# Relational attention: logits by head, a segment softmax with one carry, and a ranking that reads PSUM

**Profiler page.** One profiled execution on the slowest core, in us unless ns is written; L12 is line 12 of the kernel. 1 busy time (PEld: TensorE's weight loads), 2 busy tenths in 40 slices (PEclk: granted clock), 3 DMA queues, 4 the chain that ended last, 5 costly groups with the idle time before them and its releaser, 6 DMA issues. The chain is left out here.

```text
span 7468.7 us, 115207 instructions
## 1 busy us (share of the span) xinstructions
PE 4104.3 (55%) x25577; PEld 3373.6 (45%) x25577; DVE 4319.9 (58%) x13033; ACT 665.2 (9%) x1645; POOL 4578.5 (61%) x4846
## 2 busy tenths in 40 slices
PE   0277777522222246666646666666266666219965
PEld 0166666512222235555525555542255555117744
DVE  5333333443333245555557777756687878559967
ACT  0111111100000000000010000002111111101112
POOL 1477777657777777777727777740377777116621
PEclk9755555555555567777768888877688888559977
DMA  2422222245555545555525555531599999404410
GB/s 83 152 53 53 52 53 52 67 115 150 149 149 148 151 138 167 168 169 166 170 85 148 147 148 149 147 99 33 173 292 291 292 290 293 108 17 124 124 45 13
DMA packets 958257, 1012.04 MB, mean 136 GB/s; under 512 B 402987, under 2 KB 716659, under 8 KB 957739
## 3 DMA queue, kind: packets, MB, share of 16 engines
q1 hardware_dynamic: 663683, 490.40, 24.5%
q0 software_dynamic: 177456, 452.60, 20.2%
q10 hardware_dynamic: 117024, 68.06, 2.9%
HBM read 829.40 MB, written 181.12 MB: 135 GB/s over the span
## 5 line engine op out<-in xcount | busy, mean ns | idle before, releaser
L1195 DVE TENSOR_SCALAR l_hot<-iota,rel 128x128 f32<-128x128 f32 x3328 | 771.4, 297 | 860.5 <-PE l_sums L1380 672.3
L1165 POOL DMA_INDIRECT l_msg<-hs,l_idx x832 | 844.0, 1014 | 289.3 <-issue 221.6
L1165 POOL DMA_INDIRECT l_kvs<-kv,l_idx x832 | 811.7, 976 | 283.2 <-issue 224.2
L1165 POOL DMA_INDIRECT l_xs<-x,l_idx x832 | 816.3, 981 | 269.0 <-issue 237.1
L814 POOL DMA_INDIRECT sorted_rows<-l_rows,l_to_i x832 | 808.3, 972 | 267.4 <-issue 228.1
L1165 POOL DMA_INDIRECT l_ks<-kvm,l_idx x832 | 787.6, 947 | 266.8 <-issue 204.0
L864 PE MATMUL l_q<-l_slab,l_pt 128*128 128x128 bf16 x2496 | 303.4, 311 | 773.6 <-DVE l_pt L760 773.5
L2127 PE MATMUL l_q<-l_slab,l_pt 128*128 128x256 bf16 x2496 | 418.6, 310 | 373.3 <-DVE e_met L2089 372.7
L864 PEld LDWEIGHTS l_q<-l_slab,l_pt 128*128 128x128 bf16 x2496 | 248.7, 144 | 828.4 <-DVE l_pt L760 553.3
L1380 PE MATMUL l_sums<-l_hot,l_msg 128*128 128x128 f32 x1664 | 426.1, 438 | 255.8 <-DMA l_msg<-hs,l_idx 255.8
L1036 PE MATMUL l_backs<-l_low,l_back 128*128 128x128 f32 x2080 | 406.2, 364 | 250.8 <-DVE l_low L986 250.2
(11 more groups left out here) (408 smaller groups left out, 8254.9 us busy)
## 6 DMA issues: line engine op xcount, KB each, us to landing
l_ea<-in_ea SPq DMA_DIRECT2D x416, 256.0 KB, 2.7
l_places<-rel_rows SPq DMA_DIRECT2D x624, 128.0 KB, 3.3
l_back<-sorted_rows SPq DMA_DIRECT2D x260, 264.0 KB
v_rows<-l_ks ACTq DMA_DIRECT2D x208, 256.0 KB
l_v<-v_rows SPq DMA_DIRECT2D x208, 256.0 KB, 2.6
l_slab<-q_parts SPq DMA_DIRECT2D x416, 96.0 KB
l_slab<-x_parts SPq DMA_DIRECT2D x208, 96.0 KB, 3.2
l_slab<-m_parts SPq DMA_DIRECT2D x208, 96.0 KB
```

The source lines that it names most:

```text
L1165: return eng.indirect_dma_start(out=out, out_offset=None, in_=table, in_offset=bass.IndirectOffsetOnAxis(ap=idx, axis=0))
L1195: made = eng.tensor_scalar(hot[:, slot(b), k, :], net.iota[:, :], place, None, ALU.is_equal)
```

**Starting point.**

| | before |
|---|---|
| time, median of 3 | 7471.57 us |
| profiled execution, its own time | 7470.43 us |
| span of the profile | 7468.7 us |
| busy: PE, DVE, ACT, POOL | 55%, 58%, 9%, 61% |
| first loop, window 319 to 1441 us: POOL gathers, idle before them | 843.0 us, 274.0 us |
| of the idle before the gathers: issue, the matmuls' release | 221.6 us, 52.4 us |
| the four long scans (128x6656) | 14.0 us each |
| an elementwise DVE pass over 128x6656 f32 | 7.1 us |
| DVE busy in 6405 to 6683 us | 150.35 us |

**Computes.**

```python
decay_raw = jnp.tanh(jax.nn.relu(dec_in @ Wd1 + bd1) @ Wd2 + bd2)
decay = jnp.exp(decay_scale[None, :] * decay_raw)
euclid = euclid * decay                      # euclid: q_dst . k_src / sqrt(DH), per edge and head
m = _proj(_expmap(x, c), c)                  # the hyperbolic stage, per node
man_dist = jnp.linalg.norm(m[src] - m[dst], axis=-1)[:, None]
hyp = -hyp_beta[None, :] * man_dist * decay
alpha = jax.nn.sigmoid(logit_alpha)[None, :]
logits = alpha * euclid + (1.0 - alpha) * hyp
seg_max = jax.ops.segment_max(logits, dst, num_segments=n)
ex = jnp.exp(logits - seg_max[dst])          # its sum by dst divides later
```

**Modification.** In the first loop the marks `mine` lie in PSUM, and the scan adds against zeros. The decay's tanh and exponential, the weights of the heads, a load of the targets to every chunk and head, and the penalties `pen` (on GpSimd, in bf16) are made in `hyperbolic`. `logits` is made head by head by ScalarE and VectorE. The softmax transposes straight from the logits, with four PSUM buffers and ScalarE emptying them, runs one long scan forward and one backward, computes both carries of the chunks in one row through TensorE, and adds them in with two masked passes in four pieces; the exponential is taken while PSUM is emptied. The diff is cut: declarations of semaphores and the removed lines of the two last functions, which stand above, are left out.

```diff
@@ -29,6 +29,7 @@
+FAR = 2.0 ** 100
...
-        mine, ranks = n.sb("mine", [P, NU * K4], I32), n.sb("ranks", [P, NU * K4])
+        both = n.ps("both", [P, 2 * UNIT], I32)
+        mine, ranks, zeros = both[:, 0:NU * K4], n.sb("ranks", [P, NU * K4]), n.sb("zeros", [P, NU * K4])
...
-                    steps.done(eng.tensor_scalar(mine[:, :], net.src_block[:, :], net.blocks[:, c], None, ALU.is_equal))
+                    steps.done(eng.tensor_scalar(mine, net.src_block[:, :], net.blocks[:, c], None, ALU.is_equal))
...
-                    steps.done(eng.tensor_tensor_scan(ranks[:, :], mine[:, :], mine[:, :], net.place0[:, c], ALU.add, ALU.max))
+                    steps.done(eng.tensor_tensor_scan(ranks[:, :], mine, zeros[:, :], net.place0[:, c], ALU.add, ALU.max))
...
-                    steps.done(eng.copy_predicated(net.place[:, :], mine[:, :], ranks[:, :]))
+                    steps.done(eng.copy_predicated(net.place[:, :], mine, ranks[:, :]))
...
-def hyperbolic(net, x_row, kvm, m_parts):
+def hyperbolic(net, x_row, kvm, m_parts, dec, dec_rows, dst, pen, ends, weight):
...
@@ -1914,6 +1923,16 @@
             @block.sync
             def _(eng):
                 eng.dma_start(c[:, 0:1], everywhere(dram["L3_gnn_c_mag"], 1)).then_inc(loaded, 16)
+                eng.dma_start(dec[:, :, :].rearrange("p t h -> p (t h)"), dec_rows).then_inc(dec_in, 16)
+                for w, name in enumerate(("decay_scale", "logit_alpha", "hyp_beta")):
+                    eng.dma_start(small[:, w, :], everywhere(dram["L3_gnn_" + name], H)).then_inc(small_in, 16)
+                for w in range(CH):
+                    eng.dma_start(dst[w * H:(w + 1) * H, :], bc(cut[w:w + 1, :], [H, CE])).then_inc(dst_in, 16)
+                eng.wait_ge(edged, 1)
+                for w in range(1, CH):
+                    eng.dma_start(edge_dst[w * H:(w + 1) * H, 0:1], bc(cut[w - 1:w, last:CE], [H, 1])).then_inc(dst_in, 16)
+                for w in range(CH - 1):
+                    eng.dma_start(edge_dst[w * H:(w + 1) * H, 1:2], bc(cut[w + 1:w + 2, 0:1], [H, 1])).then_inc(dst_in, 16)
                 for i, buf, q in chunks(eng):
                     eng.wait_ge(splits, q * SPLIT_STEPS + 1)
                     mark(eng, marks)
...
                 eng.activation(th[:, :], y[:, :], ACT.Tanh).then_inc(act, 1)
+                eng.wait_ge(dec_in, 16)
+                eng.activation(dec[:, :, :], dec[:, :, :], ACT.Tanh).then_inc(bent, 1)
+                eng.wait_ge(small_in, 48)
+                eng.activation(small[:, 3, :], small[:, 1, :], ACT.Exp, scale=-1.0).then_inc(small_exp, 1)
+                eng.wait_ge(bent, 1)
+                for h in range(H):
+                    eng.activation(dec[:, :, h:h + 1], dec[:, :, h:h + 1], ACT.Exp, scale=small[:, 0, h:h + 1])
+
+            @block.gpsimd
+            def _(eng):
+                eng.memset(edge_dst[:, :], -1.0).then_inc(edged, 1)
+                eng.wait_ge(dst_in, 16 * (3 * CH - 2))
+                eng.tensor_tensor(pen[:, 1:CE], dst[:, 1:CE], dst[:, 0:last], ALU.subtract).then_inc(penned, 1)
+                eng.wait_ge(penned, 1)
+                eng.tensor_scalar(pen[:, 1:CE], pen[:, 1:CE], -FAR, None, ALU.mult)
 
...
@@ -1972,6 +2006,27 @@
                     eng.wait_ge(stored[buf], i * 32)
                     mark(eng, marks)
                     split_of(eng, steps, xx[:, bass.ds(q * CT, CT), :], m[:, buf], *(three[:, buf, :, part, :] for part in range(3)), marks)
+                eng.wait_ge(small_exp, 1)
+                eng.wait_ge(dst_in, 16 * (3 * CH - 2))
+                steps = Steps(eng, tail)
+                steps.done(eng.tensor_scalar(small[:, 3, :], small[:, 3, :], 1.0, None, ALU.add))
+                steps.done(eng.tensor_tensor(apart[:, 0:1], dst[:, 0:1], edge_dst[:, 0:1], ALU.not_equal))
+                steps.done(eng.tensor_tensor(apart[:, 1:2], dst[:, last:CE], edge_dst[:, 1:2], ALU.not_equal))
+                steps.done(eng.tensor_tensor(apart[:, 2:3], dst[:, 0:1], dst[:, last:CE], ALU.not_equal))
+                steps.done(eng.tensor_scalar(ends[:, 4:5], dst[:, 0:1], FAR, None, ALU.mult))
+                steps.done(eng.tensor_scalar(ends[:, 5:6], dst[:, last:CE], -FAR, None, ALU.mult))
+                steps.settle()
+                steps.done(eng.reciprocal(small[:, 4, :], small[:, 3, :]))
+                steps.done(eng.tensor_scalar(apart[:, :], apart[:, :], -FAR, None, ALU.mult))
+                steps.settle()
+                steps.done(eng.tensor_scalar(small[:, 5, :], small[:, 4, :], 1.0, None, ALU.subtract))
+                steps.done(eng.tensor_scalar(weight[:, 0, :], small[:, 4, :], 1.0 / DH ** 0.5, None, ALU.mult))
+                steps.done(eng.tensor_copy(pen[:, 0:1], apart[:, 0:1]))
+                steps.done(eng.tensor_copy(pen[:, CE:CE + 1], apart[:, 1:2]))
+                steps.done(eng.tensor_copy(ends[:, 0:2], apart[:, 0:2]))
+                steps.done(eng.tensor_scalar(ends[:, 2:4], apart[:, 0:2], apart[:, 2:3], None, ALU.add))
+                steps.settle()
+                eng.tensor_tensor(weight[:, 1, :], small[:, 5, :], small[:, 2, :], ALU.mult)
 
 
...
+def logits(net, met, dot, weight, dst, dst_in):
+
+    nc = net.nc
     n = net.scope("lg_")
     with n:
...
+        dist = n.sb("dist", [P, NU * K4])
+        far = n.sb("far", [P, H // 2, NU * K4])
+        act, used = n.sem("act"), n.sem("used")
+        chunks = net.dst_rows.rearrange("(c e) -> c e", c=CH)
+        by_chunk = dot[:, :, :].rearrange("p t h -> p (t h)").rearrange("p (x c h) -> p x c h", c=CH, h=H)
         with nc.Block() as block:
+            @block.scalar
+            def _(eng):
+                eng.activation(dist[:, :], met[:, :, H:H + 1].rearrange("p t o -> p (t o)"), ACT.Sqrt).then_inc(act, 1)
+                eng.wait_ge(act, 1)
+                for h in range(H):
+                    if h >= H // 2:
+                        eng.wait_ge(used, h - H // 2 + 1)
+                    eng.activation(far[:, h % (H // 2), :], dist[:, :], ACT.Copy, scale=weight[:, 1, h:h + 1]).then_inc(act, 1)
+
+            @block.vector
+            def _(eng):
+                for h in range(H):
+                    eng.wait_ge(act, h + 2)
+                    eng.scalar_tensor_tensor(out=by_chunk[:, :, :, h], in0=met[:, :, h].rearrange("p (c x) -> p x c", c=CH), scalar=weight[:, 0, h:h + 1],
+                                             in1=far[:, h % (H // 2), :].rearrange("p (c x) -> p x c", c=CH), op0=ALU.mult, op1=ALU.add).then_inc(used, 1)
+
             @block.sync
             def _(eng):
...
+                for c in range(CH):
+                    eng.dma_start(dst[c * H:(c + 1) * H, :], bc(chunks[c:c + 1, :], [H, CE])).then_inc(dst_in, 16)
+
+
+def segment_softmax(net, dot, dec, lt, run, pen, ends, masks, dst, dst_in):
+
+
+    nc = net.nc
     n = net.scope("sm_")
     last = CE - 1
+    PIECES = [(0, 4), (4, 7), (7, 10), (10, CU)]
+    TR = 4
+    piece_of = [p for p, (lo, hi) in enumerate(PIECES) for _ in range(lo, hi)]
     with n:
...
+        pair = n.sb("pair", [P, 4])
+        rows = n.sb("rows", [1, 4, P])
+        states = n.sb("states", [1, 2, P])
+        carried = n.sb("carried", [1, 2, P])
+        reach = n.sb("reach", [P, 2])
+        turned = [n.ps(f"turned{t}", [P, K4, P]) for t in range(TR)]
+        flat, spread = n.ps("flat", [1, 4, P]), n.ps("spread", [P, 2])
+        decayed, turned_s, placed = (n.sem(s) for s in ("decayed", "turned_s", "placed"))
         view = dot[:, :, :].rearrange("p (c j k) h -> p c j k h", c=CH, k=K4)
...
+        by_chunk = dot[:, :, :].rearrange("p t h -> p (t h)").rearrange("p (x c h) -> p x c h", c=CH, h=H)
+        rows_of_chunks = dot[:, :, :].rearrange("p t h -> p (t h)").rearrange("p (x q) -> p x q", q=P)
+        dec_by_chunk = dec[:, :, :].rearrange("p (c x) h -> p x c h", c=CH)
         with nc.Block() as block:
             @block.vector
             def _(eng):
...
+                for lo, hi in PIECES:
+                    part = slice(lo * K4, hi * K4)
+                    eng.tensor_tensor(by_chunk[:, part], by_chunk[:, part], dec_by_chunk[:, part], ALU.mult).then_inc(decayed, 1)
+
+            @block.tensor
+            def _(eng):
+                for j in range(CU):
+                    eng.wait_ge(decayed, piece_of[j] + 1)
+                    if j >= TR:
+                        eng.wait_ge(placed, j - TR + 1)
+                    for k in range(K4):
+                        mm = eng.transpose(turned[j % TR][:, k, :], rows_of_chunks[:, j * K4 + k, :], net.ident[:, :])
+                    mm.then_inc(turned_s, 1)
+
+            @block.scalar
+            def _(eng):
+                for j in range(CU):
+                    eng.wait_ge(turned_s, j + 1)
+                    eng.activation(lt[:, j * UNIT:(j + 1) * UNIT].rearrange("p (q k) -> p k q", k=K4), turned[j % TR][:, :, :], ACT.Copy).then_inc(placed, 1)
+
```

(175 more changed lines are left out.)

46 lines of the change are left out of this document (removed).

**Estimate beforehand.** Three stretches were taken to set the time where the change acts, the first loop running by GpSimd's gathers. Sum: 7471.6 - 175 (logits and softmax) - 49 (first loop) + 35 (hyperbolic stage) = 7283 us, range 7245 to 7330.

**Outcome.** Faster: a run takes 2.4% less time than it did.

The changed kernel takes 7294.98 us (median of four runs, 7290.94 to 7301.2) against 7473.23 us, a ratio of 0.9761 with a 95% interval of 0.9744 to 0.9778. The profiled execution took 7301.2 us, its span is 7299.5 us.

| stretch | before | after | difference | foretold |
|---|---|---|---|---|
| first loop, first gather to last | 1117.0 us | 1066.8 us | -50.2 | -49 |
| hyperbolic stage | 71.1 us | 111.6 us | +40.5 | +35 |
| logits and softmax | 277.6 us | 96.5 us | -181.1 | -175 |
| of it: logits | 56.9 | 19.5 | -37.4 | |
| turn, wait for targets, penalties | 76.1 | 16.0 | -60.1 | |

The account below looks back on a forecast made before the run.

Parts of the forecast that it names:

- Logits and softmax: 102 us foretold: Logits and softmax stage: laid out anew at 102 us together against 277.6 us, saving about 175 us.
- The logits were taken at 13 us: Logits and softmax: the logits in the new layout were put at 13 us.
- A wait of 9 us for the masks: Logits and softmax: 9 us waiting until the targets' load of some 62 us and two ScalarE passes are through.
- Scans: Logits and softmax: two scans remain of four, put at 28 us together.
- carry: Logits and softmax: the new carry, replacing both carries through DRAM, was put at 6 us.
- the three passes: Logits and softmax: three VectorE passes after the wait for the masks, put at 21 us.
- the turn: Logits and softmax: the turn with decay, after the logits, was put at 19 us.
- the last turn with its barrier: End of logits and softmax: last turn and barriers were put at 6 us.
- First loop: 49 us foretold: First gather loop: each of 52 rankings gives back 0.84 us and about 0.1 us of its neighbour, 49 us.
- a scan with one operand in PSUM leaves GpSimd alone: First loop: condition for the 49 us, that the ranking's scan then no longer lengthens GpSimd's gather from 0.95 to 1.79 us.
- Hyperbolic stage: 35 us foretold: Hyperbolic stage: 35 us longer, from stores queued behind the targets' load in SyncE's queue and GpSimd's late penalty passes (25 us).
- The three terms: Whole kernel: logits and softmax -175 us, first loop -49 us, hyperbolic stage +35 us.

**Why the prediction was right.**

**Main cause.** The kernel fell from 7473.2 to 7295.0 us because logits and softmax, where engines took turns on one path, shrank from 277.6 to 96.5 us. What the first gather loop gave back besides (50.2 us) went for the most part into a longer hyperbolic stage (40.5 us). Two pieces of the 181.1 us are shown by runs. With the second long scan each way and both carries through DRAM left out of the kernel before, it took 7413.5 us instead of 7479.5, and that stretch 28.9 instead of 91.0 us (the changed kernel, which still carries, 33.3). With the targets only loaded earlier, the wait of 27.0 us before the penalties was gone, though logits, scans and carries took 5.4 us more beside it. The rest is read from the two profiles and has no run of its own: logits 37.4 us, the penalties made elsewhere 11, the overlapped first turn 22, the subtraction, exponential and last turn 26.0.

**Logits and softmax: 102 us foretold, 96.5 measured.** Two terms of the sum were mis-sized, in opposite ways. The logits were taken at 13 us and took 19.5: a VectorE pass of 832 values, read and written at the stride of the heads, takes 1.95 us, over twice an eighth of a straight pass (7.09 / 8 = 0.89 us). The straight pass is another operation, and how much the stride alone costs was not tested. A wait of 9 us for the masks was charged and 0.2 us was there: the masks were ready after 68.7 us and not 75, and the path stood at the same point after 68.6 us and not 66. So the two errors are in part one, and by this profile a faster path ahead of that point would have gained nothing. Scans (28.7 us), carry (4.6 against 6), the three passes (23.2 against 21), the turn (16.0 against 19) and the last turn with its barrier (4.5 against 6) came near.

**First loop: 49 us foretold, 50.2 measured.** The size was right, and in the kernel before the ranking with its marks in PSUM gives 47.5 us by itself. The step behind it, that a scan with one operand in PSUM leaves GpSimd alone, was only half of the mechanism: with the scan alone so changed the loop took 1115.9 us against 1117.0, because the predicated copy behind it held a gather for 1.80 us in its place. That the change freed both is why the size came out. The Trainium skill, "SBUF — State Buffer", section "Who interferes with whom", says that a VectorE instruction with two SBUF inputs contends with a GpSimd instruction that reads SBUF. The traces agree: gathers that start under such a scan or copy with about 1 us of it to come take nearly all 1.8 us, and 0.95 us when one input lies in PSUM.

**Hyperbolic stage: 35 us foretold, 40.5 measured, and its reason partly wrong.** It was put down to the stores standing behind the targets' load in SyncE's queue and to GpSimd's penalty passes running on at the end. The wait came (21.8 us), but the queue made only some 6 us of it. With ScalarE issuing the load the wait was 15.7 us, since the store was no longer issued 7.2 us late but still took 13.7 us to issue. What is left is that the stores meet the load in the DMA engines; that is argued, and no trace here shows it engine by engine. "DMA: Bandwidth & Descriptors" of the Trainium skill, section "Queues, rings and completion order", says that SyncE and ScalarE each have a ring on the same 16 DMA engines, and this run agrees in so far as the other queue left the store as slow. GpSimd's passes took 29.9 us. The prediction had 25 as an estimate from 1.15 us for 512 elements, but two passes over 6,655 come to 29.9 by that figure, so its own working was off. And they cost not as a tail but by holding two VectorE subtractions, 18.1 us: without the passes both took 1.89 us again and the stage 87.2 us instead of 111.6. So that this term came near is partly luck: a tail that did not come stood in for a hold that was not foreseen.

**What the sum left out.** The three terms were foretold at 189 us and gave 190.8 in the profiles, but the medians differ by 178.3, and the kernel took 7295 us and not 7283. The second layer's gather loop, whose code is the same, took 1068.6 us before and 1083.6 us after; in two other kernels with the changed kernel's code up to there it took 1068.5 and 1080.5. The ranking by itself does not do it: with it alone the loop took 1070.6. Whether it is spread from one execution to another or hangs on the program as a whole stays open.

**What to carry to other kernels.**

Look in the timeline for stages in which the engines hand one another whole tensors; there every pass, scan and trip counts in full, and a carry computed in one row on the core (4.6 us for both directions) replaces a trip through DRAM and a repeated scan (31 us for each direction). Where GpSimd's gathers set a loop's pace, put one input of every VectorE instruction that overlaps them and has both in SBUF into PSUM, all of them, since with one left the loss moves there. Work that is moved onto GpSimd beside a busy VectorE is not free (18.1 us here), and neither is a load that is still under way when stores have to go out (15.6 to 21.8 us).

**What the runs showed of the hardware that was not expected.**

- A gather that starts under a VectorE scan or predicated copy with two SBUF inputs ends 0.75 to 0.81 us after that instruction does, and one that starts with 0.15 to 0.18 us of it left loses nothing. So the loop's loss stays the same when the first of two holders is removed: 1117.0 us with both, 1115.9 with one, 1069.5 with none.
- GpSimd's multiplication of 6,655 bf16 values per partition in place took 18.58 us, its subtraction of as many f32 values into bf16 11.27 us.
- VectorE's write of 832 marks per partition took 0.65 us into SBUF and 1.08 us into PSUM; the scan (1.95 us) and the predicated copy (1.08 us) did not change.
- SyncE's issue of one store took 13.55 us with the targets' load ahead of it in its own queue and 13.70 us with the load in ScalarE's, against 0.37 us in the kernel before, where no such load was under way.
